# Attention loop of a vision block: value product moved into the next score stage, keys made one iteration ahead

### Which function is being tuned?

```python
xn = layernorm(h)
Q = xn @ WQ.T + bQ;  K = xn @ WK.T + bK;  V = xn @ WV.T + bV
gate = silu(xn @ Wg.T + bg)
alpha = sigmoid(alpha_logit)          # one decay per head and channel
def step(h, qkv):                     # over the 49 tokens of an image
    q, k, v = qkv
    h = alpha[None, :, :, None] * h + k[:, :, :, None] * v[:, :, None, :]
    return h, einsum('bhi,bhij->bhj', q, h)
o = scan(step, 0, (Q, K, V))
y = residual + (o * gate).reshape(B, T, 1024) @ WO.T + bO
```

### What does the change do?

The value product of an iteration is issued inside the score stage of the next one, after its first 24 matmuls. The K projection is made one iteration further ahead, behind the gate projection, and the scaled keys go to two buffers in turn; the second is taken from `rt`, which is idle in this stage. The transposes of V stand between the Q and the V projection. VectorE scales the keys first, then gates, masks, and scales the queries. ScalarE's copy of the transposed V comes after the gate's activation. The first iteration's score and the projections of the second stand ahead of the loop, and the last value product behind it.

```diff
--- before.py
+++ after.py
@@ -124,9 +124,11 @@
         gate, at = cut(work, at, BT)
         q_dec = q_dec.rearrange("p (h t) -> p h t", h=2)
         v_tok = v_tok.rearrange("p (g c) -> p g c", g=GROUPS)
-        k_far = [k_dec[:, GROUPS * o:GROUPS * (o + n)].rearrange("p (g s) -> p g s", g=GROUPS)
-                 for o, n in zip(FAR_OFF, FAR_KEYS)]
-        k_near = k_dec[:, GROUPS * FAR_COLS:GROUPS * KCOLS].rearrange("p (g s) -> p g s", g=GROUPS)
+        key_sets = [k_dec, rt[:, 0:GROUPS * KCOLS]]
+        k_far = [[t[:, GROUPS * o:GROUPS * (o + n)].rearrange("p (g s) -> p g s", g=GROUPS)
+                  for o, n in zip(FAR_OFF, FAR_KEYS)] for t in key_sets]
+        k_near = [t[:, GROUPS * FAR_COLS:GROUPS * KCOLS].rearrange("p (g s) -> p g s", g=GROUPS)
+                  for t in key_sets]
 
         def near_queries(rows, heads, j):
             at = BT + GROUPS * NEAR_OFF[j]
@@ -510,7 +512,7 @@
                     mm = pe.transpose(bank[4][0:GT, g * P:(g + 1) * P], v_ch[:, g * GT:(g + 1) * GT], ident[:, :])
                 mm.then_inc(s_v_turned, 1)
 
-            def score(it):
+            def score(it, parity, mixed=True):
                 pe.wait_ge(s_k_scaled, it + 1)
                 pe.wait_ge(s_q_scaled, it + 1)
                 pe.wait_ge(s_masked, 2 * it + 2)
@@ -520,12 +522,12 @@
                 def far(g, j):
                     k0 = SPAN_T * j
                     n_far = SPAN_TOKENS[j] if j else SPAN_T // 2
-                    return pe.matmul(dst[g][0:FAR_KEYS[j], :, k0:k0 + n_far], k_far[j][:, g, :],
+                    return pe.matmul(dst[g][0:FAR_KEYS[j], :, k0:k0 + n_far], k_far[parity][j][:, g, :],
                                      q_dec[:, :, g * GT + k0:g * GT + k0 + n_far], start=True, stop=True)
 
                 def near(g, j):
                     k0, n = SPAN_T * j, SPAN_TOKENS[j]
-                    return pe.matmul(dst[g][k0:k0 + n, :, k0 + SPAN_T // 2:k0 + n], k_near[:, g, k0:k0 + n],
+                    return pe.matmul(dst[g][k0:k0 + n, :, k0 + SPAN_T // 2:k0 + n], k_near[parity][:, g, k0:k0 + n],
                                      near_queries(slice(0, P), slice(0, 2), j)[:, :, g, :], start=True, stop=True)
 
                 for g in range(GROUPS):
@@ -533,6 +535,8 @@
                 for g in range(GROUPS):
                     near(g, 2)
                     far(g, 1)
+                if mixed:
+                    mix_values(it - 1)
                 for g in range(GROUPS):
                     near(g, 1)
                     far(g, 0)
@@ -543,26 +547,31 @@
             def mix_values(it):
                 pe.wait_ge(s_v_ready, it + 1)
                 pe.wait_ge(s_og_done, it + 1)
+                pe.wait_ge(s_masked, 2 * it + 4)
                 for g in range(GROUPS):
-                    if g % 2 == 0:
-                        pe.wait_ge(s_masked, 2 * it + g // 2 + 3)
                     for h in range(2):
                         mm = pe.matmul(bank[5][h * D_HEAD:(h + 1) * D_HEAD, g * GT:(g + 1) * GT],
                                        v_tok[0:GT, g, h * D_HEAD:(h + 1) * D_HEAD],
                                        probs[0:GT, (2 * g + h) * GT:(2 * g + h + 1) * GT], start=True, stop=True)
                 mm.then_inc(s_pv, 1)
 
+            def project_at(q, n, mats):
+                project(2 * q + n // BLOCKS, n % BLOCKS, STEPS * q + n, (n // BLOCKS) % 2, mats=mats)
+
             def turn(q, last=False):
-                for u in range(STEPS):
+                for u in range(STEPS - 1 if last else STEPS):
                     it = STEPS * q + u
-                    score(it)
-                    end = last and u == STEPS - 1
-                    n = u + 1
-                    if not end:
-                        project(2 * q + n // BLOCKS, n % BLOCKS, it + 1, (n // BLOCKS) % 2)
-                    mix_values(it)
-                    if not end:
-                        turn_values(it + 1)
+                    score(it + 1, (u + 1) % 2)
+                    ahead = STEPS - u if last else STEPS
+                    if ahead > 2:
+                        project_at(q, u + 2, (1,))
+                    turn_values(it + 1)
+                    if ahead > 2:
+                        project_at(q, u + 2, (2, 3))
+                    if ahead > 3:
+                        project_at(q, u + 3, (0,))
+                if last:
+                    mix_values(STEPS * q + STEPS - 1)
 
 
             project(0, 0, 0, 0, first=True, mats=(0,))
@@ -577,6 +586,10 @@
             turn_z(BLOCKS - 1)
             pe.wait_ge(s_xn_read, 2 * BLOCKS)
             pe.wait_ge(s_zeroed, 1)
+            project(0, 1, 1, 0, mats=(0,))
+            score(0, 0, mixed=False)
+            project(0, 1, 1, 0, mats=(1, 2, 3))
+            project(0, 2, 2, 0, mats=(0,))
             with pe.Fori(0, CH // 2 - 1) as q:
                 turn(q)
             turn(CH // 2 - 1, last=True)
@@ -879,11 +892,11 @@
                     tables(j)
 
 
-            def scale_keys(c, it):
+            def scale_keys(c, it, parity):
                 dve.wait_ge(s_k_proj, it + 1)
                 src = bank[0][:, 0:BT].rearrange("p (g t) -> p g t", g=GROUPS)
-                for dst, off, n in [(k_far[j], FAR_OFF[j], FAR_KEYS[j]) for j in range(SPANS)] + [
-                        (k_near, FAR_COLS, GT)]:
+                for dst, off, n in [(k_far[parity][j], FAR_OFF[j], FAR_KEYS[j]) for j in range(SPANS)] + [
+                        (k_near[parity], FAR_COLS, GT)]:
                     table = tab_k[:, bass.ds(c * KCOLS + off, n)]
                     ins = dve.scalar_tensor_tensor(
                         out=dst, in0=src[:, :, 0:n], scalar=par[:, bass.ds(PB + c, 1)],
@@ -930,25 +943,31 @@
             def turn(q, last=False):
                 for u in range(STEPS):
                     it = STEPS * q + u
-                    mask_scores(it)
-                    if not (last and u == STEPS - 1):
-                        c = 2 * q + (u + 1) // BLOCKS
-                        scale_keys(c, it + 1)
-                        scale_queries(c, it + 1)
+                    ahead = STEPS - u if last else STEPS
+                    n = u + 2
+                    if ahead > 2:
+                        scale_keys(2 * q + n // BLOCKS, it + 2, n % 2)
                     gate_heads(2 * q + u // BLOCKS, u % BLOCKS, it)
+                    if ahead > 1:
+                        mask_scores(it + 1)
+                    if ahead > 2:
+                        scale_queries(2 * q + n // BLOCKS, it + 2)
                     w = u // BLOCKS
                     if u % BLOCKS == 0 and not (last and w == 1):
                         fetch_biases(2 * q + w + 1, 1 - w)
 
             dve.wait_ge(s_tables, SPANS)
-            scale_keys(0, 0)
+            scale_keys(0, 0, 0)
             scale_queries(0, 0)
+            scale_keys(0, 1, 1)
 
 
 
             dve.wait_ge(s_res_done, BLOCKS)
             dve.memset(bank[6][:, 0:BT], 0.0).then_inc(s_masked, 1)
             dve.memset(bank[7][:, 0:BT], 0.0).then_inc(s_masked, 1)
+            mask_scores(0)
+            scale_queries(0, 1)
             with dve.Fori(0, CH // 2 - 1) as q:
                 turn(q)
             turn(CH // 2 - 1, last=True)
@@ -1184,6 +1203,8 @@
                 act.wait_ge(s_bias_ready, c + 1)
                 act.activation(v_ch, bank[2][:, 0:BT], ACT.Identity,
                                bias=bias_now[w][:, 0:1]).then_inc(s_v_copied, 1)
+
+            def turned_values(it):
                 act.wait_ge(s_v_turned, it + 1)
                 act.activation(v_tok[0:GT, :, :].rearrange("p g c -> p (g c)"), bank[4][0:GT, :],
                                ACT.Copy).then_inc(s_v_ready, 1)
@@ -1210,6 +1231,7 @@
             root(BLOCKS - 1)
             affine(BLOCKS - 2)
             values(0, 0, 0)
+            turned_values(0)
             residual(BLOCKS - 1)
             affine(BLOCKS - 1)
             gates(0, 0)
@@ -1218,6 +1240,7 @@
                 for u in range(first, STEPS):
                     values(2 * q + u // BLOCKS, STEPS * q + u, u // BLOCKS)
                     gates(STEPS * q + u, u // BLOCKS)
+                    turned_values(STEPS * q + u)
 
             turn(0, first=1)
             with act.Fori(1, CH // 2) as q:
```

### What does the profiler show before the change?

The page is one execution under the profiler, slowest core; times in us unless marked ns, Lnnn a source line. Parts: engine busy times, 40 slices in busy tenths (PEclk is TensorE's granted clock), DMA queues, the critical chain, the costliest instruction groups (busy, mean ns, idle before and its releaser), DMA issues.

```text
span 799.9 us, 16812 instructions
## 1 busy us (share of the span) xinstructions
PE 773.0 (97%) x5960; PEld 748.6 (94%) x5960; DVE 508.1 (64%) x1279; ACT 290.3 (36%) x567; POOL 255.7 (32%) x228
## 2 busy tenths in 40 slices
PE   6869999999999999998999999999999999999998
PEld 6759999999999999988999999999999999999997
DVE  5886767767777673489655555555555555555554
ACT  6562122122121225864333333333333333334332
POOL 5650220220214027715333333333333333333332
PEclk9999999999999999999999999999999999999999
DMA  7300000000003001001222232322322133322122
GB/s 264 131 27 2 27 18 11 26 4 23 0 0 106 2 2 40 1 2 46 86 100 101 64 106 107 103 64 96 100 100 100 64 106 105 104 70 90 61 61 100
DMA packets 25908, 52.37 MB, mean 65 GB/s; under 512 B 3344, under 2 KB 20624, under 8 KB 25872
## 3 DMA queue, kind: packets, MB, share of 16 engines
q1 hardware_dynamic: 25872, 51.90, 20.3%
HBM read 50.08 MB, written 1.81 MB: 65 GB/s over the span
## 4 chain that ended last, share of the span: by engine, by line
PE 86%; DVE 9%; ACT 1%; issue 1%; POOL 1%; DMA 1%; SPq 0%; DVEq 0%; ACTq 0%
PE bank L424 25%; PE bank L425 24%; PE bank L426 24%; PE bank L523 4%; PE bank L550 3%; PE bank L528 3%; PE bank L510 2%; DVE moving_parts L757 1%; DMA gated_heads<-in_w_tok 1%; DVE gated_heads L867 1%; DVE router L972 1%; POOL xn_lo L1392 1%; DVE small L844 0%; DVE router L984 0%; PE bank L457 0%
## 5 line engine op out<-in xcount | busy, mean ns | idle before, releaser
L1483 POOL TENSOR_TENSOR gated_heads<-gated_heads 128x392 f32<-128x392 f32 x128 | 132.0, 1032 | 274.5 <-ACT gated_heads L1304 274.3
L1069 DVE TENSOR_TENSOR gated_heads<-bank,gated_heads 128x392 f32<-128x392 f32 x136 | 76.7, 566 | 165.1 <-POOL gated_heads L1483 144.5
L424 PE MATMUL bank<-xn_hi,weights_even 128*128 128x392 f32 x416 | 144.4, 347 | 3.9 <-DVE gated_heads L1069 2.6
L425 PE MATMUL bank<-xn_hi,weights_even 128*128 128x392 f32 x416 | 141.8, 341 | 0.0
L426 PE MATMUL bank<-xn_lo,weights_even 128*128 128x392 f32 x416 | 141.0, 339 | 0.0
L424 PE MATMUL bank<-xn_hi,weights_odd 128*128 128x392 f32 x384 | 132.8, 346 | 0.6 <-DVE gated_heads L1069 0.6
L425 PE MATMUL bank<-xn_hi,weights_odd 128*128 128x392 f32 x384 | 130.8, 341 | 0.0
L426 PE MATMUL bank<-xn_lo,weights_odd 128*128 128x392 f32 x384 | 130.1, 339 | 0.0
L1304 ACT ACTIVATE gated_heads<-bank 128x392 f32<-128x392 f32 x136 | 67.4, 499 | 165.9 <-PE bank L426 165.8
L1309 ACT ACTIVATE moving_parts<-gated_heads 128x392 fp32r<-128x392 f32 x136 | 71.6, 529 | 98.8 <-DVE gated_heads L1069 98.8
L424 PEld LDWEIGHTS bank<-xn_hi,weights_even 128*128 128x128 f32 x416 | 78.1, 188 | 5.4 <-DVE gated_heads L1069 2.9
(11 more groups left out here) (147 smaller groups left out, 1379.9 us busy)
## 6 DMA issues: line engine op xcount, KB each, us to landing
gated_heads<-comb_dram SPq DMA_DIRECT2D x128, 196.0 KB, 3.3
weights_raw<-in_w_ffn SPq DMA_DIRECT2D x17, 768.0 KB, 5.7
weights_raw<-in_w_qkvg SPq DMA_DIRECT2D x8, 512.0 KB, 4.0
gated_heads<-in_patches SPq DMA_DIRECT2D x4, 588.0 KB, 6.3
gated_heads<-in_patches SPq DMA_DIRECT2D x4, 392.0 KB, 4.6
out_ch<-token_store SPq DMA_DIRECT2D x4, 392.0 KB, 2.3
weights_raw<-in_w_o SPq DMA_DIRECT2D x2, 512.0 KB, 5.8
gated_heads<-in_patches SPq DMA_DIRECT2D x4, 196.0 KB, 3.4
```

Of the source, the lines that this page charges most:

```text
L424: pe.matmul(dst, wl, xh, start=first, stop=False)
L425: pe.matmul(dst, wh, xh, start=False, stop=False)
L1069: dve.tensor_tensor(hidden[e], bank[2 * e + 1][:, 0:BT], silu_g[e] if shared else weighted[e], ALU.mult).then_inc(s_hidden_done, 1)
L1483: pool.tensor_tensor(weighted[e], silu_g[e], comb[b % 2][:, e * BT:(e + 1) * BT], ALU.mult).then_inc(s_weighted_done, 1)
```

### What were the times without the change?

| what | value |
| --- | --- |
| median of 3 runs | 803.09 us (802.62 to 803.25) |
| profiled execution, its own time | 801.63 us |
| its span in the profile | 799.9 us |
| TensorE matmul (PE) busy | 773.0 us, 97% |
| TensorE weight load (PEld) busy | 748.6 us, 94% |
| VectorE (DVE) busy | 508.1 us, 64% |
| ScalarE (ACT) busy | 290.3 us, 36% |
| GpSimd (POOL) busy | 255.7 us, 32% |
| score line L523 on PE: idle before it | 4.0 us, released by DVE L951 |
| chain that ended last, by engine | PE 86%, DVE 9% |

### What was expected?

TensorE's matmuls were taken to set the time. -0.04 us per iteration made -1.2 us over 31 iterations, start +1.0, tail -0.5: sum -0.7, so 802.4 us, 8 times in 10 between 796.0 and 807.5.

### Faster or slower?

New time over old: 0.9911, so faster.

The changed kernel takes 796.22 us (median, 795.15 to 798.03) against 803.11 us (802.62 to 803.25): ratio 0.9911, interval 0.9894 to 0.9929, so 6.9 us faster. The forecast was 802.4. The profiled execution after took 796.76 us, its span 794.6 us (before 799.9).

The account below looks back on a forecast made before the run.

Parts of the forecast that it names:

- That TensorE sets the time and only handovers, start and tail can move: Attention loop: matmuls follow one another through all 32 iterations, only 4.0 us of waiting at the score; no product is removed.
- The handover from projection to product, -0.08 us: Last projection matmul to value product, per iteration: the 0.08 us over the usual pitch of 0.18 should vanish.
- a product shorter by 0.05 us: Value product, per iteration: its 0.82 us may shrink by about 0.05 us once it follows score matmuls.
- The transposes, +0.09 us for leaving them and nothing for entering: Transposes now between projections, per iteration: entering at the pitch of 0.18 us is free, leaving costs 0.09 us.
- The start, +1.0 us: Before the loop: second key scaling ahead of two memsets, first score 2 us later, 1.07 us of projection already done.
- the tail, -0.5 us: End of the attention stage: transposes fill the wait for the mask, saving about 0.5 us.
- The way to end slower: Cut score and projections: handover 0.2 us, not 0.09, at two new seams, +0.3 us net, 812 us; any slower end 0.31.
- The other way, 797 us: Faster case in the loop: the score's narrow matmuls hide the value product's weight loads, 797 us; any faster end 0.39.

### Why was the prediction right in its mechanism and wrong in its size?

The main cause: per iteration the change saves two handovers on TensorE between stationary operands of different classes of width (16 and 32 columns; 34, 48 and 64; 80, 98 and 128). An iteration has five such changes before and three after, and went from 7.633 to 7.328 us, 8.85 us over 29 of them. A later start took part of that back: 803.11 to 796.22 us. With the product put back ahead of the score there are five again and 7.631 us, with the product behind the score four and 7.482 us: about 0.15 us for each change.

- **That TensorE sets the time and only handovers, start and tail can move** was right. With the value product and the transposes put back ahead of the score, and the keys still an iteration ahead, the loop took 7.620 us, as before. The keys ahead give nothing by themselves. They are what allows the placement: with the product inside the score and no keys ahead TensorE waited 1.1 us at each of 24 scores, and the kernel took 832.7 us.
- **The handover from projection to product, -0.08 us, and a product shorter by 0.05 us.** The first was right (0.27 us from start to start became 0.18, -0.09). The second was too small: product and its neighbours in the score went from 1.41 to 1.26 us, -0.15. It is cheap only among matmuls of its own class, those of 34 and 48 columns.
- **The transposes, +0.09 us for leaving them and nothing for entering.** This is the step that failed, together with the 0.05 us above: it priced the new place and not the old one, and put the handover out of the product, which the matmuls behind it bear, at nothing. Leaving the transposes costs 0.08 us now, as forecast. But behind the product they took 0.48 us, and behind a projection, whose stationary operand falls into their class, 0.36. That -0.12 was in no term, nor was the -0.03 of the score's first matmuls. With them the sum per iteration is -0.31 us and not -0.04. It is the product's move that frees this, not that of the transposes: with them between the projections, as in the changed kernel, and the product alone put back ahead of the score, they took 0.36 us and the loop still 7.631; the score's first eight matmuls, now right behind the product, took 0.72 us in place of 0.65.
- **The start, +1.0 us, and the tail, -0.5 us.** The mechanism of the start was right: the second key scaling stands ahead of the memsets. But the K projection that it waits for ran at a granted clock of 0.50 and took 2.37 us where 1.07 were assumed, after TensorE had waited 2.3 us. The first score starts 3.4 us later by the change (64.60 against 59.86, less 1.35 that came about earlier) where 2 us were forecast, the second about 2.0 us later. The tail gave nothing (+0.2 us): the last product now waits 0.69 us for ScalarE's copy of V, where it had waited 0.51 for the mask. With TensorE's old order and the new start the kernel took 806.93 against 802.95 us, so start and tail cost about 4 us there (2.2 to 5.0 by the interval).
- **The way to end slower**, 0.2 us at two new seams, didn't come: the seam from Q projection to transposes costs nothing (0.17 us, the pitch), the one behind them 0.08. The other way, 797 us, gave narrow score matmuls that hide the product's weight loads as its reason. The time is close, but the reason isn't what the traces show: a load of the same class can run beside the matmul ahead of it, as that of the score behind a projection does, while at each change of class looked at the load starts only with its own matmul. The changed order has two such changes fewer.

A tiny f32 matmul between two projections shows the cost by itself: 0.385 us per iteration with 32 stationary columns and 0.228 with 128, although the latter loads four times the weights. The narrow load starts 0.27 us after the start of the matmul before it, the wide one together with it. The totals of these two kernels (807.86 and 809.6 us) don't bear this out: the wide one's trace has 3.1 us of waits in its loop for which the profile names no cause, and its slower executions have no trace.

The Trainium skill, in TensorEngine Tiling (Array Packing), section Key Properties, says that changing the tiling mode, not just the tile, drains TensorE; its section Available Configurations lists 128 rows by 128, 64 or 32 columns among the modes. The traces agree, if a matmul's mode follows from its stationary columns, which no trace names: 0.15 us for one change more (7.482 against 7.328), and a load that waits for the matmul before it. That the array drains is the Trainium skill's word for it; a trace shows only the gap.

### What carries over to other kernels?

Read the shapes in TensorE's timeline as classes of stationary width (up to 32, 64, 128 columns; nothing between 64 and 80 was run here) and count the changes per iteration; each was worth about 0.08 to 0.15 us here, in an engine whose busy share read 97% before and 96% after. Put small matmuls beside others of their class, and price a move by both places: what the block costs in the new one, and what its neighbours lose or gain in the old one. If the placement needs data earlier, make them earlier, and check the start: here a projection made ahead, right behind a wait of 2.3 us, ran at a granted clock of 0.50.

### What was not expected of the hardware?

- Going from the projections (f32r in the kernel, printed as f32 in the traces) to f32 transposes of 98 stationary columns costs nothing (0.17 us from start to start, as between projections); the way back costs 0.08 us.
- 32 and 64 columns count as different: behind matmuls of 32 and 16 columns the product took 0.82 us, as it does behind 128.
- Six projection matmuls took 2.37 us at a granted clock of 0.50 and take 1.07 us in the loop.
